# DLRM interaction tower: the last block's product round trip, its layer 1, and the order of the weight splits

## What was changed

- Last block, transfers: SyncE no longer finishes the store of y of block 6 before it writes half 0's products; the write goes right after the turn of block 6, then the reads of tiles 0 and 1 of half 0, then y's store. The reads of tile 2 of half 0 are issued by GpSimd. Of half 1's twelve reads SyncE issues five, GpSimd four and ACT three (before: four each).
- Last block, compute: layer 1 goes by input tile over four PSUM banks, one per 128 outputs, so that each tile's matmuls wait for that tile alone; each ReLU handles one 128-output part with a semaphore of its own. DVE does all ReLUs of half 0; the two engines share those of half 1. Layer 3 of half 0 writes to a bank of the products, so half 0 now waits for the last product copies (`g_evac`).
- Start: the one-hot ids come in four parts, not three, the first of one table, issued by ACT. The weight splits (rounding and remainder of the three weight items) come after the first block's lookups, ACT's later copies and DVE's first product copies, instead of right behind the tables.

```diff
-OH_PARTS = [(0, 2), (2, 5), (5, N_OH)]
+OH_PARTS = [(0, 1), (1, 2), (2, 5), (5, N_OH)]
...
-        bank_last = [bank_m, bank_c]
+        bank_last = bank_m + bank_oh
...
-        h1_last_act = sem("h1_last_act")
-        h1_last_dve = sem("h1_last_dve")
+        h1_last_ready = [sem(f"h1_last_ready{i}") for i in range(HID1 // P)]
         l2_last = sem("l2_last")
-        h2_last_ready = sem("h2_last_ready")
+        h2_last_ready = [sem(f"h2_last_ready{m}") for m in range(2)]
...
-        def read_products(queue, scratch, dst, tiles, done):
+        def read_products(queue, scratch, dst, t, cols, done):
 
 
             quads = dst.shape[2] // COLS
             step = (FEATS + 1) * quads
-            for t in tiles:
-                for s in range(COLS):
-                    at = (32 * s * FEATS + Z_FIRST[t] * (FEATS + 1)) * quads
-                    src = scratch[at:at + Z_COUNT[t] * step].rearrange("(f r) -> f r", r=step)
-                    src = src[:, quads:(WIDE + 1) * quads].rearrange("f (k q) -> f k q", q=quads)
-                    queue.dma_start(dst[0:Z_ROWS[t], t, s * quads:(s + 1) * quads], src).then_inc(done[t], 16)
+            for s in cols:
+                at = (32 * s * FEATS + Z_FIRST[t] * (FEATS + 1)) * quads
+                src = scratch[at:at + Z_COUNT[t] * step].rearrange("(f r) -> f r", r=step)
+                src = src[:, quads:(WIDE + 1) * quads].rearrange("f (k q) -> f k q", q=quads)
+                queue.dma_start(dst[0:Z_ROWS[t], t, s * quads:(s + 1) * quads], src).then_inc(done[t], 16)
...
             def write_last(j):
 
                 sp.wait_ge(g_evac, (BLOCKS - 1) * 4 + 4 + 2 * j)
                 sp.dma_start(prods_last[j], G_last[:, j].rearrange("p g q -> p (g q)")).then_inc(g_last_out[j], 16)
-                sp.wait_ge(g_last_out[j], 16)
...
             load_item(0)
-            load_ids(0, 0)
             load_item(1)
+            load_ids(sp, 1, 0)
             load_item(2)
-            load_ids(1, 0)
+            load_ids(sp, 2, 0)
             load_item(3)
-            load_ids(2, 0)
+            load_ids(sp, 3, 0)
...
-            steps(BLOCKS - 2, False)
+                steps(n)
+            turn_products(BLOCKS - 2)
+
+            write_last(0)
             sp.wait_ge(z_low_ready, BLOCKS)
-            write_last(0)
-            read_products(sp, flat_last[0], zt_last[0], range(3), z_last_in[0])
+            sp.wait_ge(g_last_out[0], 16)
+            for t in range(2):
+                read_products(sp, flat_last[0], zt_last[0], t, range(COLS), z_last_in[0])
+            store_y(BLOCKS - 2)
             write_last(1)
-            read_products(sp, flat_last[1], zt_last[1], (0,), z_last_in[1])
+            sp.wait_ge(g_last_out[1], 16)
+            read_products(sp, flat_last[1], zt_last[1], 0, range(COLS), z_last_in[1])
+            read_products(sp, flat_last[1], zt_last[1], 2, (0,), z_last_in[1])
...
+            pool.wait_ge(z_low_ready, BLOCKS)
+            pool.wait_ge(g_last_out[0], 16)
+            read_products(pool, flat_last[0], zt_last[0], 2, range(COLS), z_last_in[0])
             pool.wait_ge(g_last_out[1], 16)
-            read_products(pool, flat_last[1], zt_last[1], (2,), z_last_in[1])
+            read_products(pool, flat_last[1], zt_last[1], 1, range(COLS), z_last_in[1])
...
                 if j == 0:
                     pe.wait_ge(h1_low_ready, BLOCKS * 2)
                     pe.wait_ge(y_copied, BLOCKS)
-                else:
                     pe.wait_ge(g_evac, BLOCKS * 4 + 2)
-                for m in range(HID1 // P):
-                    mm = slice(m * P, (m + 1) * P)
-                    out = bank_last[j][m // 2][:, (m % 2) * P:(m % 2 + 1) * P]
-                    nc.tensor.matmul(out, w1_raw[:, 0, mm], xd_last[j], start=True, stop=False)
-                    for t, size in enumerate(Z_SIZE):
-                        if m == 0:
-                            pe.wait_ge(z_last_in[j][t], 16 * COLS)
-                        last = nc.tensor.matmul(out, w1_raw[0:size, t + 1, mm], zt_last[j][0:size, t, :],
-                                                start=False, stop=(t == len(Z_SIZE) - 1))
-                    if m % 2:
-                        last.then_inc(l1_last, 1)
+                outs = [b[:, 0:SUB] for b in bank_last]
+                for m, out in enumerate(outs):
+                    nc.tensor.matmul(out, w1_raw[:, 0, m * P:(m + 1) * P], xd_last[j], start=True, stop=False)
+                for t, size in enumerate(Z_SIZE):
+                    pe.wait_ge(z_last_in[j][t], 16 * COLS)
+                    for m, out in enumerate(outs):
+                        last = nc.tensor.matmul(out, w1_raw[0:size, t + 1, m * P:(m + 1) * P],
+                                                zt_last[j][0:size, t, :], start=False, stop=(t == 2))
+                        if t == 2:
+                            last.then_inc(l1_last, 1)
                 for m in range(HID2 // P):
                     mm = slice(m * P, (m + 1) * P)
                     for t in range(HID1 // P):
-                        if m == 0 and t == 0:
-                            pe.wait_ge(h1_last_act, j + 1)
-                        if m == 0 and t == 2:
-                            pe.wait_ge(h1_last_dve, j + 1)
-                        last = nc.tensor.matmul(bank_x[j][:, mm], w2_raw[:, t, mm], h1_last[j][:, t, :],
+                        if m == 0:
+                            pe.wait_ge(h1_last_ready[t], j + 1)
+                        last = nc.tensor.matmul(bank_x[m][:, 0:SUB], w2_raw[:, t, mm], h1_last[j][:, t, :],
                                                 start=(t == 0), stop=(t == HID1 // P - 1))
-                last.then_inc(l2_last, 1)
+                    last.then_inc(l2_last, 1)
                 for m in range(HID2 // P):
-                    pe.wait_ge(h2_last_ready, 2 * j + m + 1)
-                    last = nc.tensor.matmul(bank_oh[j][0:1, 0:SUB], w3[:, m:m + 1], h2_last[j][:, m, :],
+                    pe.wait_ge(h2_last_ready[m], j + 1)
+                    last = nc.tensor.matmul(bank_c[j][0:1, 0:SUB], w3[:, m:m + 1], h2_last[j][:, m, :],
                                             start=(m == 0), stop=(m == HID2 // P - 1))
                 last.then_inc(l3_last, 1)
...
+            def copy_last(j):
+                act.wait_ge(l3_last, j + 1)
+                dst = y_row.rearrange("p (s j q) -> p j s q", s=COLS, j=2)[:, j]
+                src = bank_c[j][0:1, 0:SUB].rearrange("p (s q) -> p s q", s=COLS)
+                nc.scalar.copy(dst, src).then_inc(y_last, 1)
...
-            for i in range(len(ITEMS)):
+            load_ids(act, 0, 0)
+            for i in range(len(TABLE_ITEMS)):
                 round_item(i)
                 if i == 3:
                     lookups_to_xt(0, 0)
...
                 if i == 7:
                     lookups_to_xt(0, 2)
                     rows_to_xt(0, 0, 2)
-                if i == 9:
-                    lookups_to_xt(0, 3)
-                    rows_to_xt(0, 0, 3)
-                if i == len(TABLE_ITEMS) + 1:
-                    lookups_to_xt(0, 4)
-                    if XB > 4:
-                        rows_to_xt(0, 0, 4)
+            lookups_to_xt(0, 3)
+            rows_to_xt(0, 0, 3)
+            round_dense(0)
+            lookups_to_xt(0, 4)
+            rows_to_xt(0, 0, 4)
             rows_to_xt(0, 1, 0)
-            round_dense(0)
+            for i in range(len(TABLE_ITEMS), len(ITEMS)):
+                round_item(i)
+            rows_to_xt(0, 1, 2)
+            rows_to_xt(0, 1, 4)
             act.wait_ge(small_ready, 32)
-            for g in range(2, XB, 2):
-                rows_to_xt(0, 1, g)
             with act.Fori(1, BLOCKS) as n:
                 steps(n)
 
+
             act.wait_ge(g_last_out[1], 16)
-            read_products(act, flat_last[1], zt_last[1], (1,), z_last_in[1])
-            for j in range(2):
-                act.wait_ge(l1_last, 2 * j + 1)
-                nc.scalar.activation(h1_last[j][:, 0:2, :].rearrange("p t b -> p (t b)"), bank_last[j][0][:, 0:2 * P],
-                                     ACT.Relu).then_inc(h1_last_act, 1)
-                act.wait_ge(l2_last, j + 1)
-                for m in range(2):
-                    nc.scalar.activation(h2_last[j][:, m, :], bank_x[j][:, m * P:(m + 1) * P], ACT.Relu,
-                                         bias=b2_sb[:, m:m + 1]).then_inc(h2_last_ready, 1)
-                act.wait_ge(l3_last, j + 1)
-                if j == 0:
-                    act.wait_ge(y_out, 16 * BLOCKS)
-                dst = y_row.rearrange("p (s j q) -> p j s q", s=COLS, j=2)[:, j]
-                src = bank_oh[j][0:1, 0:SUB].rearrange("p (s q) -> p s q", s=COLS)
-                nc.scalar.copy(dst, src).then_inc(y_last, 1)
+            read_products(act, flat_last[1], zt_last[1], 2, (1, 2, 3), z_last_in[1])
+            act.wait_ge(y_out, 16 * BLOCKS)
+            copy_last(0)
+            for m in (0, 2):
```

(117 more changed lines are left out.)

## What the kernel has to compute

```python
e = stack([tbl_f[ids[:, f]] for f in range(26)], axis=1)
combined = concatenate([dense[:, None, :], e], axis=1)        # (2048, 27, 128)
inter = einsum('bfd,bgd->bfg', combined, combined)
z = concatenate([dense, inter[:, iu, ju]], axis=1)            # iu, ju = triu_indices(27, k=1): 351 pairs
h = concatenate([z, dense], axis=1)                           # (2048, 607)
h = maximum(h @ W_top1 + b_top1, 0)                           # 512
h = maximum(h @ W_top2 + b_top2, 0)                           # 256
y = h @ W_top3                                                # (2048, 1)
```

## The kernel as it stood

| what | value |
|---|---|
| median of 3 runs | 383.08 us (382.5 to 383.36) |
| profiled execution: time, span in its trace | 382.46 us, 380.7 us |
| PE busy | 322.6 us (85%) |
| POOL busy | 263.9 us (69%), of which 260.7 us in 272 indirect lookups of 958 ns (L378) |
| DVE busy | 243.3 us (64%) |
| ACT busy | 107.4 us (28%) |
| chain that ended last, by engine | PE 56%, POOL 14%, issue 8%, DMA 7%, DVE 7%, SPq 3% |

### One profiled run, no edit

The page is one execution under the profiler, slowest core; times in us unless marked ns, Lnnn a source line. Parts: engine busy times, 40 slices in busy tenths (PEclk is TensorE's granted clock), DMA queues, the critical chain, the costliest instruction groups (busy, mean ns, idle before and its releaser), DMA issues.

```text
span 380.7 us, 14654 instructions
## 1 busy us (share of the span) xinstructions
PE 322.6 (85%) x6156; PEld 296.2 (78%) x6156; DVE 243.3 (64%) x670; ACT 107.4 (28%) x231; POOL 263.9 (69%) x283
## 2 busy tenths in 40 slices
PE   0756676999899989999899989997999789997177
PEld 0755456999799978998799969995999669985166
DVE  2989783984589377948496649845793739732000
ACT  2444420242223422242133122422225112422001
POOL 6777777777777777777777777777777777772020
PEclk9999966999999999999999999999999989999779
DMA  7999623452245324452436225622444234222120
GB/s 184 264 244 294 206 61 103 127 159 85 70 156 145 113 63 151 101 164 66 143 90 178 55 86 149 173 70 64 156 129 128 67 106 121 59 55 74 17 69 2
DMA packets 31535, 45.16 MB, mean 119 GB/s; under 512 B 19477, under 2 KB 21181, under 8 KB 31522
## 3 DMA queue, kind: packets, MB, share of 16 engines
q1 hardware_dynamic: 22150, 27.02, 23.8%
q0 software_dynamic: 8832, 17.90, 18.4%
q10 hardware_dynamic: 540, 0.06, 0.1%
HBM read 37.88 MB, written 7.09 MB: 118 GB/s over the span
## 4 chain that ended last, share of the span: by engine, by line
PE 56%; POOL 14%; issue 8%; DMA 7%; DVE 7%; SPq 3%; ACT 2%; ACTq 1%; DVEq 0%
POOL rows L378 14%; PE bank_oh L434 14%; PE bank_oh L435 13%; PE bank_c L417 10%; PE bank_x L399 6%; DVE onehot L707 5%; PE bank_m L442 3%; PE bank_m L443 3%; PE bank_m L446 3%; DMA stage<-tbl_dram 3%; SPq L250 2%; DVE tab_low L691 2%; PE bank_m L492 2%; DMA prods_last_dram<-stage 2%; DMA ids_b<-ids_onehot_dram 1%
## 5 line engine op out<-in xcount | busy, mean ns | idle before, releaser
L378 POOL DMA_INDIRECT rows<-tbl_dram,idx x272 | 260.7, 958 | 83.8 <-issue 79.5
L707 DVE TENSOR_SCALAR onehot<-ids_b,row_id 125x256 fp32r<-125x256 int32 x576 | 180.3, 389 | 10.2 <-DMA ids_b<-ids_onehot_dram 5.7
L434 PE MATMUL bank_oh<-onehot,tab_high 125*128 125x256 f32 x576 | 150.3, 298 | 22.7 <-DVE tab_low L691 11.4
L435 PE MATMUL bank_oh<-onehot,tab_low 125*128 125x256 f32 x576 | 143.0, 285 | 0.0
L434 PEld LDWEIGHTS bank_oh<-onehot,tab_high 125*128 125x128 f32 x576 | 111.6, 194 | 29.9 <-issue 15.2
L435 PEld LDWEIGHTS bank_oh<-onehot,tab_low 125*128 125x128 f32 x576 | 111.9, 194 | 0.0
L417 PE MATMUL bank_c<-XT 128*27 128x27 f32 x4096 | 54.7, 197 | 15.9 <-ACT XT L582 6.9
L417 PEld LDWEIGHTS bank_c<-XT 128*27 128x27 f32 x4096 | 46.6, 108 | 24.8 <-issue 21.9
L574 ACT COPY XT<-bank_oh 128x256 f32<-128x256 f32 (+1 forms) x80 | 31.6, 482 | 92.0 <-PE bank_oh L435 91.9
L399 PE MATMUL bank_x<-ident,rows 128*128 128x128 f32 x272 | 44.3, 283 | 6.6 <-DMA rows<-tbl_dram,idx 5.3
L719 DVE COPY stage<-bank_c 128x432 f32<-128x432 f32 x32 | 19.3, 605 | 39.7 <-PE bank_c L417 36.0
(11 more groups left out here) (55 smaller groups left out, 243.5 us busy)
## 6 DMA issues: line engine op xcount, KB each, us to landing
prods_dram<-stage SPq DMA_DIRECT2D x7, 864.0 KB
rows<-tbl_dram,idx POOLq DMA_INDIRECT x272
ids_b<-ids_onehot_dram SPq DMA_DIRECT2D x8, 512.0 KB, 3.8
stage<-tbl_dram SPq DMA_DIRECT2D x9, 448.0 KB
ids_b<-ids_onehot_dram SPq DMA_DIRECT2D x8, 384.0 KB, 4.4
ids_b<-ids_onehot_dram SPq DMA_DIRECT2D x8, 256.0 KB, 3.7
stage<-prods_dram SPq DMA_DIRECT2D x56, 31.5 KB
xd_raw<-dense_t_dram SPq DMA_DIRECT2D x8, 128.0 KB, 2.3
```

Source lines behind the costliest of these rows:

```text
L378: nc.gpsimd.indirect_dma_start(out=rows[:, j, at, :], out_offset=None, in_=tables[ROW_FEATS[at] - 1], in_offset=bass.IndirectOffsetOnAxis( ...
L434: nc.tensor.matmul(out, tab_high[0:KROWS, at, :], moving, start=(k == 0), stop=False)
L435: last = nc.tensor.matmul(out, tab_low[0:KROWS, at, :], moving, start=False, stop=(k == KTS[t] - 1))
L707: nc.vector.tensor_scalar(onehot[0:KROWS, at % OH_RING, :], ids_b[0:KROWS, t, :], row_id[KTS[t]][0:KROWS, k:k + 1], None, ALU.is_equal).th ...
```

## Expected

The prediction took the kernel's end as bound by a chain of DMA round trips, not an engine; 0 us for the start and 12.9 us less in the tail (367.8 against 380.7) gave 370.3 us, range 367.5 to 374.5.

## Timing with the edit

The edit saved 2.6% of the run time.

The changed kernel takes 373.11 us (median of 4 runs, 372.37 to 373.6) beside 382.99 us for the kernel before on the same chip: a ratio of 0.974, 95% interval 0.972 to 0.976, or 9.9 us. The profiled execution took 373.6 us with a span of 371.7 us, 9.0 us less than before; it is the slowest of the four executions, so differences between the two traces come out somewhat larger than those between the medians.

A forecast was written before the change was run, and what follows sets the result against it.

The forecast's parts named there:

- The tail, 12.9 us less: Last block: half 0's write starts at 342.3, not 349.2, so the span ends at 367.8 against 380.7, 12.9 us less.
- the forecast bound of 359.8: Last block: half 0's network starts at 352.4, takes under 7.4 us at full clock, and so ends by 359.8.
- I count 0 us for the reordered start: Start: GpSimd's lookups set when the last rows arrive, so time given to PE ends in waits for rows; 0 us.
- The clock, "up to 5 us more": Last layers: if PE, freed early at the start, idles longer for rows, they may run at half speed, up to 5 us more.
- The shorter ReLUs save some 0.5 us: Last block, half 1's network: shorter ReLUs save some 0.5 us, putting the store at 366.2.

## Looking back

### Why the prediction was right, and where it was off

The main cause of the gain: the write of half 0's products no longer waits behind the store of y, so the DMA round trips of both halves run while PE still has work, and PE then goes through both networks without a pause, at full clock. With only the store put back ahead of that write the kernel took 381.87 us, 8.8 us more than the changed kernel's 373.11 (7.9 by the ratios to the kernel before), so undoing this order alone takes back most of the gain. The order is needed for the gain; whether it would be enough on the network of the kernel before is another question, since the new transfers with that network took 378.67 us.

- **The tail, 12.9 us less: right in mechanism and size.** From the end of GpSimd's last lookup to the end of the span, the kernel before took 34.6 us and the changed one 21.75, a difference of 12.9. With the new tail and the old start the kernel took 370.89 us, 12.5 below the 383.35 of the kernel before in those runs. Single terms shifted against each other. Counted from the last lookup, half 0's network began 0.75 us later than forecast, mainly because the last interactions before it took 3.17 us and not the 2.38 of the kernel before; its end, 359.6 once GpSimd's 3.9 us are taken off, met the forecast bound of 359.8. The forecast had half 1 start on its first tile when the reads brought it, at 360.2; in the run the reads did not hold it, and it began when PE was done with half 0: its dense matmuls at 363.4, tile 0's at once behind them. The last store came at 370.1, less 3.9 is 366.2, as forecast.
- **"I count 0 us for the reordered start": this step failed, by 3.9 us in the profile and 2.2 us by the medians.** That GpSimd sets when the last rows arrive was right. Its 272 lookups run nearly without gaps: beside the fixed 0.3 us it waited for PE ten times, 3.0 us in all, before, and eight times, 2.4 us, after. So PE's earlier end of block 0 (interactions done at 61.3 us and not at 63.8) gained almost nothing. But the step asked only what the start gives PE and not what it takes from GpSimd, and GpSimd has no slack to absorb a delay. Three delays came.
  - First, 1.5 us: ACT now issues the first load of the one-hot ids at 0.75 us, in the same moment as SyncE's load of the row indices; that 17 KB load landed after 3.3 us and not 1.8, and the first lookup began at 4.33 and not 2.84. With this load alone moved back to SyncE the first lookup was at 2.94 and the last ended 1.5 us earlier (time 372.4).
  - Second, about 1 us: the moved weight splits fall beside more lookups. Between 47 and 58 us the lookups exceeded their usual 0.94 us by 1.7 us in sum, and by 0.7 in the kernel before and with the splits alone put back (371.86). How much it is depends on how the two engines happen to fall together: in two other kernels with this start, the one with y's store first and the one with the old network, it was 0.9 and 2.7.
  - Third, about 1.3 us: before 30 us the lookups exceeded it by 2.2 us and not 0.9 (the first lookup left out), where no weight split runs. No part of the change orders this: in the same two kernels it was 0.6 and 2.9.

  The times of the two runs with one part of the start undone lie too near the changed kernel's to decide; the positions in the traces do, each from a single execution. With the whole start undone the time was 370.89 (369.35 to 371.57), clear of the changed kernel's 372.37 to 373.6; there the last lookup ended 3.5 us earlier and the span 2.8 us.
- **The clock, "up to 5 us more": not needed.** PE's fall to half speed was held out as what could take some of the gain back. By the numbers it is in the range but hardly in the likeliest time: 383.08 less the 12.9 of the tail is already 370.2, and 370.3 was forecast. In the changed kernel the clock stayed at 1.00 from 346 us on, since PE no longer waited. So the 2.8 us between 370.3 and the measured 373.11 are the start that was counted as nothing, and the tail alone, at 370.89, lay close to the forecast. That 373.11 still fell within 367.5 to 374.5 was luck: the room had been left for another loss. The price of the clock was real in other runs: with y's store first PE waited 3.5 us for tile 0, its clock fell to 0.5, and half 0's network took 15.4 us from first matmul to last and not 6.4.
- **"The shorter ReLUs save some 0.5 us": right for what it names, but the new network did more.** From the first matmul of the last half to its store it was 7.4 us before and 6.8 after. Yet with the old network in the new tail the kernel took 378.67 us, 5.6 more (4.2 by the ratios). Now that transfers and half 0's network coincide, ACT, which issues three of half 1's reads (2.63 us), would also be due for half 0's first ReLU; that ReLU came at 362.86 though its input was ready at 359.3, PE idled 2.2 us, and the clock fell to half for some 6 us. With all ReLUs of half 0 on VectorE this does not arise. How much of the 5.6 us goes to the ReLUs, and how much to layer 1 by tile or the four banks by themselves, was not tried; that the late ReLU makes the pause is read from the trace. The costs of the two parts when undone, 8.8 and 5.6 us, are not shares of the tail's 12.9: each brings back a pause of PE and with it a loss of clock.

### What to carry to other kernels

An engine with a gapless row of work is the place to price every change first, also changes to other engines' work: ask what shares its first input's path and what runs beside it. When transfers are moved earlier, list what their issuing engines have to do in that stretch; an engine that spends 2.6 us on issuing three DMAs is absent from the compute path for as long. Near the end, price a pause of TensorE with the slower clock that follows it.

### What the hardware showed that was not expected

**Two small loads at once.** The 17 KB index load landed after 1.8 us in the kernel before, where SyncE alone issued, and after 3.3 us in the changed one, where ACT issued a 128 KB load in the same moment (3.4 to 5.1 us in three other kernels of this kind); the first lookup, which waits for it, came at 2.84, 2.84 and 2.94 us in the three kernels of the first kind, and at 4.33, 4.45, 4.59 and 6.14 in the four of the second. The Trainium skill, "DMA: Bandwidth & Descriptors", section "Queues, rings and completion order", says that each DMA engine takes turns between the queues it has work for, packet by packet. The traces agree in direction; whether turns are the cause of these 1.5 us no run here isolates.

**Lookups beside VectorE.** A lookup takes 0.94 us, but the two below, which start 0.08 us after a VectorE operation with two SBUF inputs, took 1.96 us each. Timeline of the changed kernel:

```profile
8.33 1.23 DVE L690 TENSOR_TENSOR tab_low<-stage,tab_high 125x1024 fp32r<-125x1024 f32 x1 [0.59 <-ACT tab_high L567]
8.41 1.96 POOL L379 DMA_INDIRECT rows<-tbl_dram,idx  x1 [0.30 <-issue]
...
10.60 1.23 DVE L690 TENSOR_TENSOR tab_low<-stage,tab_high 125x1024 fp32r<-125x1024 f32 x1 [1.04 <-ACT tab_high L567]
10.68 1.96 POOL L379 DMA_INDIRECT rows<-tbl_dram,idx  x1 [0.30 <-issue]
...
12.94 0.94 POOL L379 DMA_INDIRECT rows<-tbl_dram,idx  x1 [0.30 <-issue]
```

Four more, of 1.10 to 1.74 us, stand between 49 and 58 us beside the moved splits, a `memset` and `xd_low`. Not every such lookup is long: one from 14.19 us, beside the same kind of operation from 14.18, took 0.95. So it seems to matter where in the lookup the other operation falls; no run varied this by itself. The Trainium skill, "SBUF — State Buffer", section "SBUF: two separate sides", names a port pair that VectorE and GpSimd share and hold for a whole instruction, and counts VectorE's operations with two SBUF inputs among those that take it, against a GpSimd operation that reads SBUF. The long lookups beside such operations agree; that some are not lengthened the page does not tell, and no run here isolates the port.

**Interactions beside the reads.** The last block's second interactions (L421, 256 small matmuls) took 2.38 us in the kernel before and in the one with y's store first, where y's store and one large write ran at that time, and 3.12 to 3.26 us in the five kernels whose small reads of half 0 ran beside them, at a granted clock of 1.00 in the changed kernel as in the kernel before. This was so in each of the seven traces; its cause was not tried.
